# A graph-attention kernel: gathers spread over more steps, equality marks made once in setup, and part of the last scaling on another engine

**Trace summary.** The page is one execution under the profiler, slowest core; times in us unless marked ns, Lnnn a source line. Parts: engine busy times, 40 slices in busy tenths (PEclk is TensorE's granted clock), DMA queues, the critical chain, the costliest instruction groups (busy, mean ns, idle before and its releaser), DMA issues.

```text
span 688.4 us, 12491 instructions
## 1 busy us (share of the span) xinstructions
PE 597.7 (87%) x3105; PEld 523.8 (76%) x3105; DVE 612.2 (89%) x2682; ACT 515.8 (75%) x1166; POOL 431.7 (63%) x394
## 2 busy tenths in 40 slices
PE   1699258979989988989999999999998999999993
PEld 1588157869979877878778778887887878899992
DVE  1599479999999997899999899999989989999883
ACT  3552024778969876788889788888977989899997
POOL 3257577877778877568868877887887752111112
PEclk9999999999999999899999999999999999999998
DMA  9977574367867757568668677777876776665655
GB/s 257 367 244 254 111 247 155 109 209 214 255 216 233 225 186 237 157 192 264 208 205 253 211 239 231 237 237 213 250 239 196 230 219 193 191 207 187 205 180 174
DMA packets 137266, 148.63 MB, mean 216 GB/s; under 512 B 13928, under 2 KB 125695, under 8 KB 137194
## 3 DMA queue, kind: packets, MB, share of 16 engines
q1 hardware_dynamic: 117070, 119.09, 55.0%
q0 software_dynamic: 15536, 26.45, 13.8%
q10 hardware_dynamic: 4588, 2.28, 1.3%
HBM read 111.51 MB, written 56.41 MB: 244 GB/s over the span
## 4 chain that ended last, share of the span: by engine, by line
DVE 25%; PE 24%; POOL 24%; issue 19%; DMA 3%; ACT 2%; SPq 2%; POOLq 0%; ACTq 0%; DVEq 0%
POOL G L723 20%; PE R L1036 16%; PE A L1026 8%; DVE junk L1131 5%; DVE X L1403 4%; DVE stats L1409 4%; POOL rstd L752 3%; DVE M L1361 3%; DVE X L1118 2%; ACT X L885 1%; DVE ea_own L1118 1%; SPq L576 1%; DMA dsw<-ds_table,win_i 1%; DMA c_lin<-c_out 1%; DMA X<-in_L_gnn_Wn 1%
## 5 line engine op out<-in xcount | busy, mean ns | idle before, releaser
L1036 PE MATMUL R<-WT,AT 128*128 128x256 f32 x1564 | 413.7, 391 | 18.3 <-ACT AT L869 13.2
L723 POOL DMA_INDIRECT G<-in_x,srcidx x313 | 330.0, 1054 | 101.4 <-issue 89.0
L1036 PEld LDWEIGHTS R<-WT,AT 128*128 128x128 f32 x1564 | 277.5, 193 | 61.6 <-ACT AT L869 29.5
L878 ACT ACTIVATE R<-bn_all,has_col 128x256 f32<-128x256 f32 x391 | 186.9, 478 | 67.5 <-DVE X L1403 63.3
L885 ACT ACTIVATE X<-X,nmr,rstd 128x256 f32<-128x256 f32 x391 | 228.2, 587 | 9.8 <-DVE nmr L1444 9.7
L1026 PE MATMUL A<-M,G 128*128 128x160 f32 x1252 | 226.2, 304 | 0.7 <-DVE M L1361 0.7
L1026 PEld LDWEIGHTS A<-M,G 128*128 128x128 f32 x1252 | 208.5, 194 | 17.7 <-DVE M L1361 0.8
L1403 DVE SCALAR_TENSOR_TENSOR X<-R,X 128x256 f32<-128x256 f32 x391 | 160.0, 409 | 10.0 <-PE R L1036 9.6
L752 POOL TENSOR_TENSOR rstd<-var_e,power 128x8 f32<-128x8 f32 (+2 forms) x50 | 87.1, 1741 | 124.2 <-DVE var_e L1438 123.5
L1409 DVE BATCH_NORM_STATS2 stats<-X 128x6 f32<-128x256 f32 x391 | 161.1, 412 | 0.0
L869 ACT COPY AT<-A 128x320 f32<-128x320 f32 x313 | 129.0, 412 | 29.7 <-PE A L1026 23.3
(11 more groups left out here) (149 smaller groups left out, 300.6 us busy)
## 6 DMA issues: line engine op xcount, KB each, us to landing
X<-in_x SPq DMA_DIRECT2D x97, 512.0 KB, 5.4
out<-X SPq DMA_DIRECT2D x97, 512.0 KB, 3.5
X<-in_edge_attr SPq DMA_DIRECT2D x21, 320.0 KB, 7.7
ea_own<-in_edge_attr SPq DMA_DIRECT2D x18, 320.0 KB, 7.0
G<-in_x,srcidx POOLq DMA_INDIRECT x313, 4.3
ds_table<-in_dst ACTq DMA_DIRECT2D x1, 1552.0 KB
ds_table<-in_src SPq DMA_DIRECT2D x1, 1552.0 KB
c_table<-c_lin SPq DMA_DIRECT2D x1, 1296.0 KB
```

Of the source, the lines that this page charges most:

```text
L723: pool.indirect_dma_start(G[:, g % RG, :], None, x, bass.IndirectOffsetOnAxis(ap=srcidx[:, g:g + 1], axis=0), bounds_check=N - 1, oob_is_e ...
L878: act.activation(projected(t), bn_all[:, :], ACT.Copy, scale=has_col[:, t:t + 1])\
L1036: mm = pe.matmul(projected(t), AT[:, c, at:at + P], WT[:, c, :], start=False, stop=(c == KC - 1), skip_group_check=True)
```

**Starting point.**

| What | Value |
|---|---|
| Median of 3 runs | 688.08 us (686.82 to 690.05) |
| The profiled execution: its time, its span | 690.16 us, 688.4 us |
| VectorE (DVE) busy | 612.2 us, 89% of the span |
| TensorE (PE) busy | 597.7 us, 87% |
| ScalarE (ACT) busy | 515.8 us, 75% |
| GpSimd (POOL) busy | 431.7 us, 63% |
| One gather on GpSimd, 313 of them | 1,054 ns |
| TensorE waiting for `alpha` at line 1018, 10 times | 32.7 us, the longest 17.8 us |
| ScalarE's last 17 scalings, in one row from 675.62 us on | 8.70 us |
| Last `nmr` on VectorE starts | 680.86 us |

**Reference program.**

```python
h = x @ Wn.T + bn                                   # 50000 x 256
e = edge_attr @ We.T + be                           # 25000 x 256
xj = h[src]
a = leaky_relu(sum((xj + e) * attn, axis=-1), 0.01)
m = segment_max(a, dst)                             # softmax over the edges of one target
a = exp(a - m[dst])
a = a / (segment_sum(a, dst)[dst] + 1e-16)
out = relu(segment_sum(xj * a[:, None], dst))
y = x + out
return (y - mean(y)) / sqrt(var(y) + 1e-5)          # over the 256 columns
```

**Change tried.** It has four parts. After the first 12 steps 17 gathers are issued in 20 steps, where it was 18 in 20. The row that says which neighbouring edges have the same target is made for all windows in setup, is stored and loaded back by batches, and stands in `cont` for each batch; the additive penalty `neg` that is made from it moves from VectorE to ScalarE. In the schedule, the first five batches after the first have the short pace (four before), its turn back of `alpha` comes one step later behind `alpha`, and in the long pace `recip`, `alpha`, the turn back and the columns come one step earlier against the same first step; as the pace is counted back from the use, the parts ahead of them move by a step. Of the last 15 tiles VectorE scales the 7 odd ones.

```diff
-CALM = (2, 3, 4, 5, 6, 7, 8, 9, 10, 11, 12, 13, 15, 16)
-BRISK = (1, 2, 2, 3, 3, 4, 5, 6, 6, 7, 7, 8, 9, 10)
-PACE = [None] + [BRISK] * 4 + [CALM] * (NB - 5)
+CALM = (2, 3, 4, 5, 6, 7, 8, 9, 10, 11, 11, 12, 14, 15)
+BRISK = (1, 2, 2, 3, 3, 4, 5, 6, 6, 7, 7, 8, 10, 11)
+PACE = [None] + [BRISK] * 5 + [CALM] * (NB - 6)
...
-    return min(NS, max(need(t), 0) + RG, GATHERED_BEFORE + early + 9 * (t + 1 - early) // 10)
+    return min(NS, max(need(t), 0) + RG, GATHERED_BEFORE + early + 17 * (t + 1 - early) // 20)
...
+def applied_by_dve(t):
+
+    return t >= NT - LAG and t % 2 == 1
...
+            def penalty(k):
+
+                rows = slice(0, BATCHES[k])
+                if k == 0:
+                    act.wait_ge(s_cont, CONT_LOADS)
+                else:
+                    act.wait_ge(s_shift, k)
+                act.activation(neg[rows, :], cont[rows, k, :], ACT.Identity, bias=minus_big[rows, 0:1],
+                               scale=BIG).then_inc(s_neg, 1)
...
+            dve.memset(cont_w[0:TR, :, 0:1], 0.0).then_inc(dve_step, 1)
+            dve.memset(cont_w[0:TR, :, P:P + 1], 0.0).then_inc(dve_step, 1)
+            steps[0] += 2
+            dve.wait_ge(dve_step, steps[0])
+            dve.tensor_tensor(cont_w[0:TR, :, 1:P], dr[0:TR, :, 1:P], dr[0:TR, :, 0:P - 1], ALU.is_equal)\
+                .then_inc(s_same, 1)
...
-                    if part == "masks":
-                        if k == 0:
-                            dve.wait_ge(s_dwin2, DWIN_LOADS)
-                        else:
-                            dve.wait_ge(s_alpha, k)
-                        dve.tensor_tensor(cont[rows, 1:P], dwin[rows, k, 1:P], dwin[rows, k, 0:P - 1],
-                                          ALU.is_equal).then_inc(s_soft, 1)
-                        dve.wait_ge(s_soft, done + 1)
-                        dve.tensor_scalar(neg[rows, :], cont[rows, :], -1.0, BIG, ALU.add, ALU.mult)\
-                            .then_inc(s_soft, 1)
...
+            def apply(t):
+                dve.wait_ge(s_offset, group_of(t) + 1)
+                tile = X[:, t % RX, :]
+                dve.tensor_scalar(tile, tile, rstd[:, t:t + 1], nmr[:, t:t + 1], ALU.mult, ALU.add)\
+                    .then_inc(s_apply_dve, 1)
...
+                    if 0 <= t - LAG < NT and applied_by_dve(t - LAG):
+                        apply(t - LAG)
```

More of the change, by code:

```diff
@@ L101 @@
 HOT_SLOT, COUNT_SLOT, MASKED_SLOT, EDGES_SLOT, SPREAD_SLOT, HAS_SLOT = 1, 3, 5, 6, 8, 10
-WT_AT, DWIN_AT, DWIN_BACK_AT, TURN_AT, SRC_AT, PARTS_AT = 6, 10, 24, 8, 9, 11
+WT_AT, CONT_AT, CONT_BACK_AT, TURN_AT, SRC_AT, PARTS_AT = 6, 10, 24, 8, 9, 11
 CHECK_AT, SCORES_AT, FLAG_AT, WEIGHTS_AT, ZERO_FIRST = 18, 21, 20, 2, 4
@@ L135 @@
     [None] + [DONE[k] + PACE[k][i] for k in range(1, NB)] for i in range(14))
-MASKS = [None] + [max(0, Z[k] - 3) for k in range(1, NB)]
+PENALTY_AT = [None] + [max(0, Z[k] - 3) for k in range(1, NB)]
 def scored_to(t):
@@ L172, with group_of, applied @@
 LAST_STEP = NT + LAG
+def group_of(t):
+    return next(v for v, (first, n) in enumerate(VGROUPS) if first <= t < first + n)
+def applied_by_dve(t):
+    return t >= NT - LAG and t % 2 == 1
+def applied(t):
+    by_dve = sum(applied_by_dve(i) for i in range(t + 1))
+    return t + 1 - by_dve, by_dve
 def stages(*parts):
@@ L213, in gnn_kernel @@
         c_lin = dram("c_lin", [1, E], F32)
-        dwin_dram = dram("dwin_dram", [TB * TR, P], F32)
+        cont_dram = dram("cont_dram", [TB * TR, P + 1], F32)
         cwin_dram = dram("cwin_dram", [TB * TR, P], F32)
@@ L292, in gnn_kernel @@
         part = sb("part", [P, 2, NM * MS], BF16)
-        dwin = sb("dwin", [BMAX, NB, P])
+        cont = sb("cont", [BMAX, NB, P + 1])
+        minus_big = sb("minus_big", [P, 1])
         cwin = sb("cwin", [BMAX, NB, P])
-        cont = sb("cont", [BMAX, P + 1])
         neg = sb("neg", [BMAX, P + 1])
@@ L339, in gnn_kernel @@
         rows_f = part_of_X(2, TB * FIRST_COLS).rearrange("p (a b) -> p a b", a=TB)
+        cont_w = part_of_X(2, TB * (P + 1)).rearrange("p (a b) -> p a b", a=TB)
         away = part_of_X(6, TB * P).rearrange("p (a b) -> p a b", a=TB)
@@ L398, in gnn_kernel @@
         s_win = sem("s_win")
-        s_dwin = sem("s_dwin")
-        s_dwin2 = sem("s_dwin2")
+        s_cont_w = sem("s_cont_w")
+        s_cont = sem("s_cont")
         s_ea = [sem(f"s_ea{i}") for i in range(ERING)]
@@ L429, in gnn_kernel @@
         s_srcm = sem("s_srcm")
+        s_same = sem("s_same")
+        s_neg = sem("s_neg")
+        s_apply_dve = sem("s_apply_dve")
         s_srcidx = sem("s_srcidx")
@@ L541, in batch_rows @@
             return pairs + [(lambda to: to[:, EVEN, :], even)]
-        DWIN_LOADS = 16 * len(batch_rows(dwin_dram, 0))
+        CONT_LOADS = 16 * len(batch_rows(cont_dram, 0))
         CWIN_LOADS = 16 * len(batch_rows(cwin_dram, 1))
@@ L620, in _ @@
                 for q in range(XGROUPS):
-                    sp.wait_ge(s_apply, min(XGROUP * (q + 1), NT))
+                    by_act, by_dve = applied(min(XGROUP * (q + 1), NT) - 1)
+                    sp.wait_ge(s_apply, by_act)
+                    if by_dve:
+                        sp.wait_ge(s_apply_dve, by_dve)
                     for rows, at in group_parts(out, q):
@@ L837, in _ @@
                     act.copy(WT[:, :, :], R[0][:, :].rearrange("p (c d) -> p c d", c=KC)).then_inc(s_WT, 1)
[L838 to L846, removed]
+                if c == CONT_AT:
+                    act.wait_ge(s_same, 1)
+                    act.dma_start(cont_dram[:, :].rearrange("(k p) e -> p k e", p=TR), cont_w[0:TR, :, :])\
+                        .then_inc(s_cont_w, 16)
+                if c == CONT_BACK_AT:
+                    act.wait_ge(s_cont_w, 16)
+                    for at, rows in batch_rows(cont_dram, 0):
+                        act.dma_start(at(cont), rows).then_inc(s_cont, 16)
             act.wait_ge(s_cready, 1)
@@ L881, in apply @@
             def apply(t):
-                if (t, VAR) in VGROUPS or t in (VGROUPS[-2][0], VGROUPS[-1][0]):
-                    act.wait_ge(s_offset, [first for first, _ in VGROUPS].index(t) + 1)
+                act.wait_ge(s_offset, group_of(t) + 1)
                 tile = X[:, t % RX, :]
@@ L888, in _ @@
             with act.If(windows_fit(act)):
+                penalty(0)
                 exponentials(0)
@@ L896, in _ @@
                 for t in range(LAST_STEP):
+                    if t in PENALTY_AT:
+                        penalty(PENALTY_AT.index(t))
                     if t in EXPO:
@@ L902, in _ @@
                         seed(t + SEED_LEAD)
-                    if 0 <= t - LAG < NT:
+                    if 0 <= t - LAG < NT and not applied_by_dve(t - LAG):
                         apply(t - LAG)
@@ L1139, in _ @@
             dve.memset(wrong[:, :], 0.0).then_inc(dve_step, 1)
-            dve.memset(cont[:, 0:1], 0.0).then_inc(dve_step, 1)
-            dve.memset(cont[:, P:P + 1], 0.0).then_inc(dve_step, 1)
-            steps[0] += 5
+            dve.memset(minus_big[:, :], -BIG).then_inc(dve_step, 1)
+            steps[0] += 4
             link(dve.tensor_copy(node0[:, :], node0_i[:, :]))
@@ L1288, in softmax @@
             def softmax(k, *parts):
-                rows, done = slice(0, BATCHES[k]), 10 * k
+                rows, done = slice(0, BATCHES[k]), 8 * k
                 for part in parts:
-                    if part == "masks":
-                        if k == 0:
-                            dve.wait_ge(s_dwin2, DWIN_LOADS)
-                        else:
-                            dve.wait_ge(s_alpha, k)
-                        dve.tensor_tensor(cont[rows, 1:P], dwin[rows, k, 1:P], dwin[rows, k, 0:P - 1],
-                                          ALU.is_equal).then_inc(s_soft, 1)
-                        dve.wait_ge(s_soft, done + 1)
-                        dve.tensor_scalar(neg[rows, :], cont[rows, :], -1.0, BIG, ALU.add, ALU.mult)\
-                            .then_inc(s_soft, 1)
                     if part == "z":
@@ L1310, in softmax @@
                     if part == "leaky":
-                        dve.wait_ge(s_soft, done + 3)
+                        dve.wait_ge(s_soft, done + 1)
                         dve.scalar_tensor_tensor(out=a[rows, :], in0=z[rows, :], scalar=SLOPE,
@@ L1315, in softmax @@
                     if part == "runmax":
-                        dve.wait_ge(s_soft, done + 4)
+                        dve.wait_ge(s_soft, done + 2)
+                        dve.wait_ge(s_neg, k + 1)
                         dve.tensor_tensor_scan(runmax[rows, :], neg[rows, 0:P], a[rows, :], -BIG, ALU.add,
@@ L1319, in softmax @@
                     if part == "segmax":
-                        dve.wait_ge(s_soft, done + 5)
+                        dve.wait_ge(s_soft, done + 3)
                         dve.tensor_tensor_scan(backward(segmax[rows, :]), backward(neg[rows, 1:P + 1]),
@@ L1324, in softmax @@
                     if part == "shifted":
```

(19 more changed lines are left out.)

**Estimate beforehand.** VectorE, closely followed by TensorE, was taken to bound 115 to about 600 us, then TensorE alone. Gains of 4.9, 4 and 0.7 us sum to 9.6 us at most, less 2.5 us for TensorE: 681.0 us, between 674.5 and 687.5.

**Outcome.** Run time went up by 6.3%.

The changed kernel took 732.80 us (median of 4 runs, 732.16 to 734.66) against 687.46 us before: ratio 1.0632, 95% interval 1.0607 to 1.0658. It is 45 us slower, outside the predicted range. The profiled execution has a span of 731.0 us, where it was 688.4.

The account below looks back on a forecast made before the run.

Parts of the forecast that it names:

- the sum: Forecast total for the whole kernel: 9.6 us gain at most, less 2.5 us where TensorE becomes the limit, giving 681.0 us.
- The rival: VectorE, batches from the sixth: 6.3 us of gathered-row waits double or triple, giving 692 us; slower by over 0.5% 0.06.
- the fuller engine: From 115 to about 600 us VectorE is busier than TensorE: 94.9 and 97.8 us against 94.9 and 95.5.
- The gain on rstd: VectorE's waits for rstd, 14.3 us in 11: fewer gathers ahead on GpSimd bring it about 0.5 us earlier, saving 4 us.
- The marks off VectorE: Marks and penalty come off VectorE, 0.269 + 0.218 us per batch; ten batches count, saving 4.9 us.
- On ScalarE the penalty: The penalty moved to ScalarE costs it about 0.3 us per batch, within its slack.
- The tail: End of kernel: 7 of ScalarE's last 17 scalings move to VectorE, end set by last nmr; about 0.7 us saved.

**Why the prediction was wrong.**

**The main cause.** The slower gather schedule takes away the lead of the gathers over the scores. GpSimd waits for VectorE once in 8 steps, for the variance var_e from which it computes rstd, and this wait then stands in front of rows that VectorE needs at once. With the gather rate alone put back to 18 in 20 steps the kernel took 678.4 us instead of 732.8, and VectorE's waits for gathered rows went from 63.0 us to none. In step 148 the kernel before had issued 175 spans and needed 167 scores; the changed one has issued 168 and needs 166, rounded up to a whole group of four, 168. The next score needs four more spans. GpSimd stops for var_e and then computes rstd and issues the four gathers; from the start of rstd until the fourth landed the trace has 10.3 us, and VectorE had 3.9 us of other work.

**It is the place in the order, not the supply.** With the same slow rate but six spans more of lead the kernel took 674.2 us, the fastest measured, and had no row waits. With the gathers of three steps moved to the front of each of GpSimd's waits, and nothing else, it took 691.3 us, with 19.6 us of row waits. With 1.2 spans more of lead it took 709.5 us, with 39.8 us.

**The step that failed: the waits for gathered rows, which the sum put at nothing.** The sum of 681.0 us had no term for the lead that the slower rate takes away. The prediction had it only as a rival: the 6.3 us of waits for gathered rows on VectorE would "double or triple", to 19 us at most and a time of 692 us, with a chance of 0.06 for any outcome slower by over 0.5%. The rival saw rightly that the scores catch up with the rows. It did not have GpSimd's wait for var_e in front of the gathers, nor that rows are waited for in groups of four. The measured size is 63.0 us, in 16 waits.

The kernel before already had two waits for rows of 4.1 and 2.1 us, at 275 and 292 us, where its lead was smallest. They were scaled by a factor, but where the lead is used up such waits come back in almost every group of 8 steps, and the changed kernel has them from 258 to 494 us. Counting steps gives the size: rstd 1.7 us, 1.3 us for each missing span of the group of four and 4.3 us of landing, less 1.5 us for each step that VectorE can still do. With half a step for the one in which VectorE makes var_e, and summed over the groups of 8 steps, this is an estimate of about 60 us for the changed schedule and 5 us for the one before, against the measured 63.0 and 6.3; without that half step or with a whole one it is 73 or 50 us. It was worked out after the result.

**A smaller misreading.** The prediction called VectorE the fuller engine in both stretches of 100 us. From 300 to 400 us it was no fuller than TensorE, 94.86 against 94.89 us.

**The gain on rstd: right in kind, and near in size once the lead is there.** The prediction put 4 us on VectorE's shorter waits for rstd, as fewer gathers stand ahead of it on GpSimd. In the changed kernel the waits for it fell from 14.3 to 4.9 us, but VectorE's row waits also slow everything that feeds rstd, so that number proves little. Without row waits it shows: with the rate put back the waits for rstd are 15.1 us and the time 678.4 us, with the slow rate and six spans more of lead they are 9.6 us and the time 674.2 us, 4.2 us less.

**The marks off VectorE: consistent, not measured alone.** The prediction put 4.9 us on taking the marks and the penalty off VectorE, 0.269 + 0.218 us in each of 10 batches. With the gather rate put back, the profiled span is 12.2 us shorter than before (676.2 against 688.4). VectorE is 2.7 us less busy over the whole run, and that includes 7 added scalings of 0.4 us, so about 5.5 us came off it elsewhere; its waits from 115 us on are 6.1 us less (23.1 against 29.2), mainly because the 6.3 us for rows are gone. Together that is 11.6 us, near the 12.2 us. TensorE was also 8.5 us less busy with the same instructions (589.2 against 597.7 us), at a mean granted clock of 0.993 against 0.98; how much of the gain is due to that stays open. On ScalarE the penalty took 0.387 us for a batch, where the prediction had about 0.3.

**A part that was passed over.** The sum had no term for what the moved softmax schedule does to the lead. By step 108 it asks for 129 scores, where it was 134, and so raises the lead by five spans there, just where the kernel before had its row waits. By this count that is why rows are never waited for when the rate is put back; the moved schedule was not run alone.

**The tail: nothing gained.** The prediction put a gain of 0.7 us on giving 7 of the last scalings to VectorE. Measured from the end of the last projection to the end of the span, the tail took 11.4 us before (676.99 to 688.4) and 12.1 us in the changed kernel (718.93 to 731.0), although the last scaling ended 7.33 us behind the projection before and 5.95 us now. With the gather rate put back or with six spans more of lead the tail took 12.1 us as well. What ran behind the last scaling grew from 4.1 to 6.1 us, and those are the stores. Each is for four tiles and now waits for the odd ones, so the DMA has little to do first and then everything at once, as two stretches of 2 us of the changed kernel show (start:end, length, clock, DMA share, GB/s):

```profile
722.00:724.00 2.00, 0.93 0.36 122
724.00:726.00 2.00, 0.50 0.97 311
```

Before, the stretch that answers to the first, at 680 to 682 us, had a DMA share of 0.80 at 268 GB/s. This reading was not tested by a run of its own; if it holds, relieving ScalarE does not help where the store of the last tiles is the end.

The Trainium skill, Perfetto Trace Analysis, section "Optimization Strategy", tells to look for the gaps on the engine that one wants to speed up, in the stretch in question, and to find the semaphore and the instruction behind each. This case agrees: the engine was VectorE, and its 63.0 us of gaps were set by the order on GpSimd, which was busy for 58% of the span.

**What to carry to other kernels.**

An engine that both feeds a consumer and waits for that consumer closes a ring in its program order: everything behind the wait is late by the wait, its own work, the issue and the landing. When a prefetch schedule is thinned, count for each such wait how many items are issued ahead of it and how many the consumer needs until the next can land, rounded up to the group that is waited for; here 1.2 spans more were worth 23 us. An average rate that meets the demand, and an issuing engine that is idle for some 40% of the span, say nothing about that. Thin the rate only after the lead is built, as the kernel with the six extra spans does.

**What was not expected of the hardware.**

The granted clock was 0.50 from 30 to 90 us in the changed kernel, that is the lower of the two levels (1.2 against 2.4 GHz), where the profiled execution of the kernel before had 1.00; these are the two stretches of the changed kernel (start:end, length, busy time of TensorE, of its weight loads, of VectorE, ScalarE and GpSimd; clock, DMA share, GB/s):

```profile
30.00:60.00 30.00, 22.87 (x105) 20.12 (x105) 26.23 (x193) 12.48 (x29) 16.64 (x16) 0.50 0.87 290
60.00:90.00 30.00, 12.39 (x55) 10.23 (x55) 17.96 (x122) 4.37 (x14) 19.77 (x19) 0.50 0.61 158
```

It cost nothing that can be seen. TensorE was busy for 22.9 us in the first stretch against 22.7 us before, the 118 small matmuls of the setup at line 983 took 322 ns on average against 329, and the first score of the main loop began at 94.7 us against 95.9. The low stretch belongs to the execution and not to the change: with the gather rate put back the setup is the same and the granted clock was 1.00 in it. The mean granted clocks fit that: 0.92 in this execution and 0.96 to 0.965 in the other three of the changed kernel, and 0.926 to 0.929 in 4 of the 13 runs of the kernel before, 0.978 to 0.991 in the rest. Further on, the clock fell to 0.86 from 300 to 350 us, where TensorE idled in pieces of up to 5.7 us. The trace names ScalarE's copies of the sums as what it waited for, and ScalarE in turn waited for VectorE, which stood at its row waits. With the rate put back the clock stayed at 1.00 in this stretch. That part of the clock's loss is a consequence of the waits.
